# 16-head attention: an unread 512-column matmul between the first and the second pair of banks of each score group

## The diff under test

One call is added at the end of `first_pair_free`. The helper it calls is that of the twelve unread matmuls; with a count of 1 it writes 512 columns into the first bank of the group's first pair, which the group's own first matmul then starts afresh. It comes behind the wait for the first pair and ahead of the wait for the second pair, 28 times in all. It waits for nothing of its own.

```diff
                     pe.wait_ge(dn_ready, NB)
                 if n >= 2:
                     pe.wait_ge(*emptied(2 * n - 3))
+                keep_busy(pairs[2 * n % 3], 1)
 
             def second_pair_free(n):
```

## What the kernel has to compute

```python
D_K = D_MODEL // NUM_HEADS          # 128 // 16 = 8
Q = _split(query @ W_q.T)           # query = layernorm(x), 4 x 512 tokens
K = _split(key @ W_k.T)             # key = value = ctx_1024, 4 x 77 tokens
V = _split(value @ W_v.T)
scores = jnp.einsum('bhqd,bhkd->bhqk', Q, K) / jnp.sqrt(jnp.float32(D_K))
scores = jnp.where(mask, -jnp.inf, scores)
attn_w = jax.nn.softmax(scores, axis=-1)
out = jnp.einsum('bhqk,bhkd->bhqd', attn_w, V)
merged = out.transpose(0, 2, 1, 3).reshape(B, Sq, D_MODEL)
return merged @ W_o.T
```

## Baseline

| | |
|---|---|
| time, median of 3 runs | 333.62 us (329.45 to 334.39) |
| profiled execution: its own time / its span | 332.17 us / 330.3 us |
| TensorE busy | 245.4 us (74%) |
| VectorE busy | 212.8 us (64%) |
| ScalarE busy | 125.8 us (38%) |
| GpSimd busy | 114.8 us (35%) |
| mean granted TensorE clock | 0.856 of full speed |
| chain that ended last, shares | PE 45%, DVE 33%, ACT 6%, issue 6%, DMA 4%, POOL 4% |
| the 16-head attention | about 97 to 192 us of the span |
| the experts | about 200 us to the end |

### Its profile

One profiled execution on the slowest core, in us unless ns is written; L12 is line 12 of the kernel. 1 busy time (PEld: TensorE's weight loads), 2 busy tenths in 40 slices (PEclk: granted clock), 3 DMA queues, 4 the chain that ended last, 5 costly groups with the idle time before them and its releaser, 6 DMA issues.

```text
span 330.3 us, 6193 instructions
## 1 busy us (share of the span) xinstructions
PE 245.4 (74%) x2009; PEld 177.6 (54%) x2009; DVE 212.8 (64%) x727; ACT 125.8 (38%) x286; POOL 114.8 (35%) x248
## 2 busy tenths in 40 slices
PE   7693954571878899999789939668598889899800
PEld 7593842110633334445434428558488889899800
DVE  4779595687979725747957886857836355454414
ACT  5134316542712254175344623313234344444300
POOL 4005220920275000030047551473177724344410
PEclk9778785555599999999899976979969999999965
DMA  7200000499934000000001149345612969680047
GB/s 208 72 0 2 0 1 7 144 346 354 318 84 100 0 2 0 2 0 2 2 0 58 44 138 282 119 131 178 200 57 77 352 215 302 186 232 20 27 138 243
DMA packets 31342, 38.34 MB, mean 116 GB/s; under 512 B 8606, under 2 KB 22421, under 8 KB 31311
## 3 DMA queue, kind: packets, MB, share of 16 engines
q1 hardware_dynamic: 24000, 22.02, 22.6%
q0 software_dynamic: 4160, 13.98, 12.0%
q10 hardware_dynamic: 3151, 1.96, 1.9%
HBM read 22.76 MB, written 15.47 MB: 116 GB/s over the span
## 4 chain that ended last, share of the span: by engine, by line
PE 45%; DVE 33%; ACT 6%; issue 6%; DMA 4%; POOL 4%; SPq 1%; POOLq 0%; DVEq 0%; ACTq 0%
PE wide L1076 13%; PE bank L1085 4%; PE duo L1085 3%; DVE mC L1341 3%; PE wide L917 2%; DMA space<-expert_out 2%; PE bank L946 2%; DVE st L1133 2%; PE wide L913 2%; DMA xs<-in_x 2%; DVE space L1322 2%; PE bank L934 2%; DVE space L1489 2%; DVE space L1485 2%; PE wide L722 2%
## 5 line engine op out<-in xcount | busy, mean ns | idle before, releaser
L1076 PE MATMUL wide<-space,w1r 128*128 128x128 f32 x468 | 62.6, 286 | 0.0
L1076 PEld LDWEIGHTS wide<-space,w1r 128*128 128x128 f32 x468 | 59.0, 202 | 0.2
L439 POOL DMA_INDIRECT expert_out<-space x39 | 38.4, 983 | 37.7 <-ACT space L671 33.7
L1485 DVE SCALAR_TENSOR_TENSOR space<-space,wide 128x384 f32<-128x384 f32 x39 | 21.6, 553 | 41.0 <-ACT space L664 40.9
L380 POOL TENSOR_SCALAR rvp<-mv 128x4 f32<-128x4 f32 x10 | 2.8, 283 | 114.2 <-DVE mv L1136 113.8
L428 POOL DMA_INDIRECT expert_rows<-pay,slot x32 | 31.4, 980 | 23.7 <-DVE slot L1447 14.2
L1085 PE MATMUL bank<-w_s,space 128*128 x120 | 18.3, 291 | 10.8 <-DVE space L1489 10.8
L1341 DVE TENSOR_REDUCE mC<-wide 128x8 f32<-128x616 f32 x22 | 17.1, 792 | 12.7 <-PE duo L890 10.5
L664 ACT ACTIVATE space<-wide 128x384 f32<-128x384 f32 x39 | 19.1, 490 | 11.9 <-PE wide L1076 9.5
L1489 DVE TENSOR_TENSOR space<-space,wide 128x384 f32<-128x384 f32 x39 | 21.6, 553 | 1.9 <-PE wide L1076 0.6
L567 ACT ACTIVATE space<-wide 103x512 f32<-103x512 f32 (+1 forms) x32 | 16.8, 600 | 14.4 <-PE wide L917 9.0
(11 more groups left out here) (246 smaller groups left out, 520.0 us busy)
## 6 DMA issues: line engine op xcount, KB each, us to landing
w1r<-in_w1T SPq DMA_DIRECT2D x39, 352.0 KB, 4.3
expert_rows<-blank POOLq DMA_DIRECT2D x2, 3240.0 KB, 17.1
expert_rows<-blank POOLq DMA_DIRECT2D x1, 2808.0 KB, 27.7
space<-expert_rows SPq DMA_DIRECT2D x39, 72.0 KB, 3.5
xs<-in_x SPq DMA_DIRECT2D x4, 256.0 KB, 4.2
w_s<-in_w2T SPq DMA_DIRECT2D x2, 512.0 KB, 5.1
space<-expert_out SPq DMA_DIRECT2D x4, 256.0 KB, 5.8
space<-expert_out ACTq DMA_DIRECT2D x4, 256.0 KB, 5.0
```

The lines of the kernel that those rows point to most:

```text
L439: pool.indirect_dma_start(planes, bass.IndirectOffsetOnAxis(ap=mpay[:, i % XRING, D:D + 1].bitcast(I32), axis=0), my[:, i % XRING, :], Non ...
L1076: ins = pe.matmul(wide[:, 2 * (i % 2) + g, c * P:(c + 1) * P], w1r[:, i % RING, g * F + F0[c]:g * F + F0[c] + P], mhT[:, i % 2, :])
L1485: link(dve.scalar_tensor_tensor(out=msil[:, i % 2], in0=mth[:, i % 2], scalar=1.0, in1=wide[:, 2 * (i % 2), 0:NF * P].rearrange("p (c t) - ...
```

## Forecast, written ahead of the run

The prediction took the attention as bound by VectorE's maxima, then TensorE, then small router operations on VectorE. A 2.0 us delay less 0.9 us for the clock gave +1.1 on 333.6: 334.7 us, range 331.0 to 338.5.

## Timing with the edit

New time over old: 1.0153, so slower.

| | before | after |
|---|---|---|
| time, median of 10 runs | 333.67 us (329.45 to 335.22) | 338.53 us (334.59 to 340.92) |
| ratio, with its 95% interval | | 1.0153 (1.0088 to 1.0218) |
| span of the profiled execution | 330.3 us | 335.7 us |
| TensorE busy | 245.4 us | 248.7 us |
| VectorE busy | 212.8 us | 213.2 us |

The change makes the kernel slower by 1.5%, about 5.1 us (0.0153 x 333.7). Each ratio in this document leaves out executions that took over 1.5% more than the fastest one of the same kernel, and the medians do not, so that the quotient of two medians can differ from the ratio. Lines of the file are one higher after the change: L886 is L887 now, L946 is L947, and L860 is the unread matmul.

A forecast was written before the change was run, and what follows sets the result against it.

The forecast's parts named there:

- What the unread matmuls cost: Attention: 28 matmuls take 6.0 us of TensorE; most hide, about ten (2.0 us) delay the router of batch 0.
- six waits counted for the mask matmuls: Attention, between the groups' pairs: six TensorE waits of L886 hold 2.6 us, each hiding one added matmul.
- The price of one matmul: Each added matmul of 512 columns costs 0.215 us of TensorE at full clock, all 28 cost 6.0 us.
- What the half-clock stretch at the projection of batch 1 costs: Around 163 to 167 us: half clock costs 1.7 us; an even chance that it goes, worth 0.9 us.
- a further half-clock stretch only at the start of the experts: Start of the experts: the half-clock stretch follows an idle TensorE that no group touches, so it stays.
- way to the slow side: Most matmuls on the path (5 us), experts' shifted start meets longer half clock: 341 us; slower by over 2%: 0.06.

## Afterwards

### Why the prediction was wrong

The prediction was a delay of 2.0 us from matmuls in the part of the attention where TensorE is full, less 0.9 us for an even chance that a half-clock stretch would go: +1.1 us. Measured were medians of 338.53 us against 333.67, and a ratio of 1.0153 (1.0088 to 1.0218), which is +5.1 us. That is just above the upper end of the range given, 338.5 us, and far from its middle. In the first profile of each kernel the change is 5.4 us longer, and all of it lies in two places: 2.09 us ahead of the router matmuls of batch 0, where the unread matmuls took TensorE's time, and 3.28 us between the transposes of batch 1's router and the projection of batch 2, where TensorE was granted half its clock. The first is shown to be the change's own. The second is shown to be the half clock behind a wait, and the kernel before pays for it too in some executions; how much of it the change adds on average stays open.

**What the unread matmuls cost: this term was right.** The prediction said that nine matmuls hide in waits between the pairs, some more in the part bound by VectorE, and that ten land on the path and delay the router of batch 0 by 2.0 us. It came 2.09 us later, counted from the start of the attention (56.78 against 54.69 us), and 1.87 us later than in two further profiles of the kernel before (54.91 us). With only the ten kept that have no wait to hide in, that distance was 56.73 us; with only the nine that have one, 54.65 us, and the time was 0.9973 of before (0.9934 to 1.0012). One reading was off without harm: of the six waits counted for the mask matmuls, one of 0.41 us lies ahead of a group's first pair and not between its pairs. The price of one matmul, 0.215 us, was taken from four matmuls of 512 columns in 0.86 us. The Trainium skill ("TensorE: Matmul & The Clock Gate", section "Wait — 56ns, not 53.3ns?") gives 215.7 ns from start to start for 512 columns at full clock, and the trace agrees.

**What the half-clock stretch at the projection of batch 1 costs: the step that failed.** The prediction summed the slower instructions of that stretch (1.7 us) as if they lay on the path, and set half of it, 0.9 us, against the delay. They cost nothing that can be measured. From the router matmuls of batch 0 to the transposes of batch 1's router there are 20.80 us with the stretch and 20.78 us in the changed kernel without it; in two more profiles of the kernel before it is 20.75 us, once with the projection at half clock (1.88 us) and once at full clock (1.16 us). The terms came from the chain that the profile gives as the last to end, and that chain leads here through TensorE and joins VectorE's payload at 172.06 us behind 0.46 us for which it shows no wait. But VectorE had begun the payload at 171.46 us, when GpSimd's inverse root was ready; it waits 3.3 us for that in both kernels. The way leads through VectorE's maxima, residual and statistics and GpSimd's inverse root. The projection at half clock ended at 165.24 us, and VectorE, busy with maxima until then, read it at 165.28. TensorE at full clock only finished earlier and stood idle longer: 2.58 us instead of 1.18.

**The term that was missing.** The prediction looked for a further half-clock stretch only at the start of the experts, and put none behind this idle time. Behind it TensorE was granted 0.50 for 6 us (176 to 182 us), and there it is on the path: the router's matmuls took 1.87 us instead of 1.06, and eight products with V 0.85 instead of 0.43. The distance from those transposes to the projection of batch 2 went from 12.39 to 15.67 us. With 12 more unread matmuls in the idle time the clock stayed at 1.00, the distance was 12.61 us, and the ratio 1.0054 (1.0015 to 1.0094) instead of 1.0153: by estimate 3.3 us back of the 5.1, though the two intervals overlap by a little. What is left, 1.8 us (0.5 to 3.1), is about the delay of the router of batch 0.

**How far the second part is the change's doing stays open.** The one profile that the prediction had showed the kernel before without half clock at the router of batch 1, with 87.9 us from the first mask matmul to the projection of batch 2. Two more profiles of the same kernel had 91.1 and 90.9 us, with the half clock at that router as in the changed kernel. Both profiles of the changed kernel had it; so had those with only three, nine or ten of its matmuls. The one with nine had it in an execution of 332.61 us, below the median of before. Against the two longer profiles of before, the changed kernel is only about 2 us longer up to that projection (93.2 and 92.9 us). Its measured excess is 2.9 us at the least, so something more than these 2 us is there on average. The ten matmuls without a wait carry most of it: alone they gave 1.0120 (1.0077 to 1.0162), 4.0 us, with 2.0 ahead of the router of batch 0.

One reading is that the change makes the half clock at that router more frequent. Filling the idle time with 12 unread matmuls brought nothing certain in the kernel before (1.0030, 0.9985 to 1.0075), where in the changed one it brought 3.3 us; but the filling also delays an execution with the short wait by 1.2 us, and how often each form comes was not counted. Another is that the rest arises outside the attention, which was not followed up: the attention started at 94.8 to 98.2 us in the three profiles of the kernel before and at 97.2 and 96.8 us in the two of the changed one, so that single profiles can't tell.

Nor is it shown why the stretch falls where it does. In the three profiles of the kernel before, the half clock was at the projection in one, at the router in another, at both in the third. The Trainium skill (the same page, section "What's actually happening") says that the clock's monitor runs freely and doesn't start anew with a kernel, so that the point where the clock changes varies. That it varies is what the three profiles show; that the free-running monitor is the reason, no run here shows.

**What the prediction gave as its way to the slow side** was more matmuls on the path and a longer half-clock stretch at the start of the experts. From the projection of batch 2 to the end there are 145.19 us before and 145.26 after: in this pair of profiles the loss was all made ahead of that. In the other profiles of the two kernels this part took 145.19 to 145.94 us.

### What to carry to other kernels

A filler matmul is free only where the engine waits for a later event than its own end; count the groups that have such a wait, and price the rest in full (here 2 us for ten, and nothing for nine in waits). Before a slow-clock stretch is put into the sum, follow the leg around it: if another engine's chain has the same length with and without it, its going brings nothing and only turns into idle time, and what follows that idle time may be on the path. A chain that a profile gives as the last to end can lead through an engine that was not waited for; check it at the instruction where it changes engine. Take several profiles of the kernel before when the clock matters, since one shows one position of the stretch only.

### What the runs showed of the hardware that was not expected

One unchanged kernel had its half-clock stretch in different places in three executions: the projection took 2.05, 1.16 and 1.88 us, and the router's matmuls, which start 11 us behind the start of that projection, took 1.04, 1.67 and 1.88 us.

Ahead of the transposes of batch 1's router, an idle time of 1.2 us did not bring the half clock in one execution of the kernel before, and stood ahead of it in another; so did 1.18 us in the kernel before with 7 unread matmuls in that place. One of 2.56 to 2.69 us stood ahead of it in all six profiles that had one. With 12 unread matmuls in that place the clock stayed at 1.00 behind them, in one profile of the changed kernel and in one of the kernel before; in the latter the projection ahead was at half clock, and the wait would have been the short one.
